# A graph layer on one core: edge steps of 128 with a sum that starts at zero, and a routed stage whose output bias and scaling run one tile later with four scatters in flight

**Profiler page.** How to read it: one execution, slowest core, us unless ns; L and a number is a source line. 1 busy time by engine, 2 the same in 40 slices (tenths; PEclk the granted TensorE clock), 3 DMA queues, 4 the chain that set the end, 5 groups by cost and what they waited for, 6 DMA issues and landing times. The chain is left out here.

```text
span 4690.8 us, 52753 instructions
## 1 busy us (share of the span) xinstructions
PE 3949.6 (84%) x12283; PEld 1911.7 (41%) x12284; DVE 2341.5 (50%) x5095; ACT 627.2 (13%) x1106; POOL 2688.3 (57%) x2828
## 2 busy tenths in 40 slices
PE   4869998978888459999999999999799994888886
PEld 2124444444444223333333333333455552666665
DVE  7874543434444125555555555555444447655554
ACT  5001111111111000000000000000111111244443
POOL 0667777777777327777777777777000003355654
PEclk7569998989998779999999999999899997999999
DMA  0011111111111057777777777777211112366665
GB/s 17 5 65 55 38 46 37 46 37 46 37 46 37 24 213 215 216 216 213 216 215 216 216 211 216 215 214 214 85 58 57 56 63 108 68 113 113 113 113 94
DMA packets 266620, 537.62 MB, mean 115 GB/s; under 512 B 75159, under 2 KB 112791, under 8 KB 264190
## 3 DMA queue, kind: packets, MB, share of 16 engines
q0 software_dynamic: 162560, 392.46, 31.8%
q1 hardware_dynamic: 103934, 143.94, 8.9%
HBM read 431.11 MB, written 105.11 MB: 114 GB/s over the span
## 5 line engine op out<-in xcount | busy, mean ns | idle before, releaser
L868 POOL DMA_INDIRECT rows<-h_dram,idx x1216 | 1164.6, 958 | 436.9 <-issue 285.1
L952 PE MATMUL sums<-rows,onehot 128*128 128x512 f32 x2432 | 1219.6, 621 | 185.5 <-DMA rows<-h_dram,idx 135.3
L541 POOL DMA_INDIRECT recs_dram<-rec,place_i x960 | 933.3, 972 | 306.7 <-issue 306.6
L952 PEld LDWEIGHTS sums<-rows,onehot 128*128 128x128 f32 x2432 | 404.8, 189 | 989.9 <-DMA rows<-h_dram,idx 450.9
L903 DVE TENSOR_TENSOR y<-y,sums 128x512 f32 x608 | 416.7, 685 | 689.0 <-PE sums L952 682.2
L885 DVE TENSOR_SCALAR onehot<-iota_f,dw 128x128 f32<-128x128 f32 x1226 | 369.8, 359 | 0.0
L1036 POOL TENSOR_TENSOR rstd<-mv,half 128x4 f32<-128x4 f32 x16 | 16.1, 1009 | 521.2 <-DVE mv L1057 521.2
L1465 POOL DMA_INDIRECT out<-w,idx_r x136 | 216.7, 1593 | 153.9 <-DMA out<-w,idx_r 133.1
L1043 ACT ACTIVATE pr<-logit 128x32 f32<-128x32 f32 x16 | 3.7, 229 | 2082.2 <-DVE logit L1087 2082.2
L1169 PE MATMUL up<-tT,w 128*128 128x512 f32 x512 | 253.7, 659 | 0.0
L1181 PE MATMUL down<-mix,hT 128*128 128x512 f32 x512 | 231.4, 596 | 5.9 <-ACT hT L1048 5.9
(11 more groups left out here) (287 smaller groups left out, 4848.6 us busy)
## 6 DMA issues: line engine op xcount, KB each, us to landing
rows<-h_dram,idx POOLq DMA_INDIRECT x1216, 3.7
xin<-in_x SPq DMA_DIRECT2D x18, 1024.0 KB, 8.7
recs_dram<-rec,place_i POOLq DMA_INDIRECT x1088
qT_sb<-qT_dram SPq DMA_DIRECT2D x65, 256.0 KB, 4.2
qT_dram<-qT SPq DMA_DIRECT2D x16, 1024.0 KB, 3.9
h_dram<-h_sb SPq DMA_DIRECT2D x16, 1024.0 KB, 5.3
y<-in_x SPq DMA_DIRECT2D x8, 2048.0 KB, 22.5
yn_dram<-dst_w SPq DMA_DIRECT2D x64, 256.0 KB, 2.1
```

The lines of the kernel that those rows point to most:

```text
L541: pool.indirect_dma_start(out=A["recs"][:, :], out_offset=bass.IndirectOffsetOnAxis(ap=T.place[:, c:c + 1], axis=0), in_=T.rec[:, c, :], i ...
L868: pool.indirect_dma_start(out=rows[:, slot, :], out_offset=None, in_=A["h"][:, :], in_offset=bass.IndirectOffsetOnAxis(ap=idx[:, u, c:c + ...
L952: ins = nc.tensor.matmul(sums[:, bank(s), :], onehot[:, bank(s), h, :], rows[:, slot, :], start=(h == 0), stop=(h == 1))
```

**Starting point.**

- time, median: 4704.23 us
- the profiled execution: its own time, and its span: 4692.52 us, 4690.8 us
- mean granted TensorE clock: 0.921 of full speed
- busy over the span: PE 84%, PEld 41%, DVE 50%, ACT 13%, POOL 57%
- nodes stage: first to last matmul of line 952: 1692.5 to 3294.8 us
- window 1650 to 1760 us: POOL busy 25.00 us with 27 instructions, DMA 229 GB/s
- window 2400 to 2800 us: PE 364.25, DVE 209.82, POOL 299.69 us busy, DMA 215 GB/s
- routed stage, window 4100 to 4690 us: PE 474.51, DVE 289.31, ACT 233.38, POOL 340.69 us busy, DMA share 0.61; 124 scatters
- copy of the indices in the routed loop, line 1450: 136 times, mean 746 ns
- scatter in the routed stage: 4.8 us from issue to landing

**Computes.**

```python
xn = layernorm(x)
h  = xn @ weight.T
gnn = segment_sum(edge_weight[:, None] * h[src], dst, num_segments=8192)
mix = linear_attention(xn) @ w_proj + b_proj      # 8 heads
x = x + gnn + mix
t = layernorm(x)
shared = sum over 2 experts of gelu(t @ sw1.T + sb1) @ sw2.T + sb2
routed = sum over the best 2 of 8 experts of p_e * (gelu(t @ rw1[e].T + rb1[e]) @ rw2[e].T + rb2[e])
out = x + shared + routed
```

**Patch.** In the nodes stage a step is one chunk of 128 edges: 36 steps for each pair of node tiles, with one gather, one one-hot matrix, one product and one add each. `y` starts at zero, written half by VectorE and half by ScalarE, and the load of `y` with `x` goes; `x` comes tile by tile beside the attention's operand and is added with the attention product. The projection's bias is added, an eighth of it, to the mixing matrix in the context stage. The ring of gathered rows has 12 slots. In the edges stage tables have 1152 columns in place of 1216 and 608. In the routed stage GpSimd's loop is unrolled and takes its indices straight from `ids`; a scatter has a semaphore of four in turn, and waits for the last three scatters only up to the use before (at the first and last tile of an expert, for all three); `sums_out` and `scaled` are done for tile j-2 in place of j-1, and TensorE's transposes of the next rows stand ahead of those of the hidden tile.

```diff
-MACRO = ROWS // 2
-STEPS = 19
+STEPS = 36
 ALL_STEPS = STEPS * PAIRS
-GRING = 9
-GATHERS = GRING + 2
+GRING = 12
 ARING = 6
...
 # context_stage
-                    nc.vector.tensor_copy(T.mix[:, j, :], m_ps[:, j, :]).then_inc(S["c_dve"], 1)
+                    nc.vector.tensor_tensor(T.mix[:, j, :], m_ps[:, j, :], part[:, :], ALU.add).then_inc(S["c_dve"], 1)
...
 # nodes_stage, sync
+                    sp.dma_start(xs[:, a % 2, :], x4[blk, :, a, :].rearrange("o p d -> p (o d)")).then_inc(S["n_xt"][a % 2], 16)
...
-                for c in range(8):
-                    w = TILES // 8
-                    sp.dma_start(y[:, c * w:(c + 1) * w, :], x3[:, c * w:(c + 1) * w, :]).then_inc(S["n_x"], 16)
...
 # nodes_stage, gpsimd
-                        for c in range(CHUNKS):
-                            slot = c % GRING if c < CHUNKS - 2 else GRING + c % 2
-                            if c % 2 == 0 and c < CHUNKS - 2:
-                                back = (c + 1 - GRING) // 2 if c + 1 >= GRING else c // 2 - GRING // 2 - 1
-                                wait_apart(pool, S["pool_passed"], S["agg_done"], n * STEPS + back + 1 + ARING)
+                        for c in range(STEPS):
+                            slot = c % GRING
+                            if c % 2 == 0 and not (isinstance(n, int) and n == 0 and c + 2 <= GRING):
+                                wait_apart(pool, S["pool_passed"], S["agg_done"], n * STEPS + c + 2 - GRING + ARING)
...
 # nodes_stage, vector
-                    for h in range(2):
-                        c = 2 * s + h
-                        ins = nc.vector.tensor_scalar(onehot[:, bank(s), h, :], T.iota_f[:, :], dw[:, slot, c:c + 1],
-                                                      dw[:, slot, CHUNKS + c:CHUNKS + c + 1], ALU.is_equal, ALU.mult)
-                    ins.then_inc(S["hot"], 1)
+                    nc.vector.tensor_scalar(onehot[:, s % ARING, :], T.iota_f[:, :], dw[:, slot, s:s + 1],
+                                            dw[:, slot, STEPS + s:STEPS + s + 1], ALU.is_equal, ALU.mult).then_inc(S["hot"], 1)
...
-                dve.wait_ge(S["n_x"], 16 * 8)
+                for c in range(8, 16):
+                    w = TILES // 16
+                    nc.vector.memset(y[:, c * w:(c + 1) * w, :], 0.0).then_inc(S["n_zero"], 1)
+                dve.wait_ge(S["n_zero"], 16)
...
-                                nc.vector.tensor_tensor(att[:, :], bias[:, :], o_ps[:, :], ALU.add).then_inc(S["o_sb"], 1)
+                                nc.vector.tensor_tensor(att[:, :], xs[:, i, :], o_ps[:, :], ALU.add).then_inc(S["o_sb"], 1)
...
 # nodes_stage, tensor
-                            for h in range(2):
-                                c = 2 * s + h
...
-                                ins = nc.tensor.matmul(sums[:, bank(s), :], onehot[:, bank(s), h, :], rows[:, slot, :],
-                                                       start=(h == 0), stop=(h == 1))
+                            ins = nc.tensor.matmul(sums[:, s % ARING, :], onehot[:, s % ARING, :], rows[:, s % GRING, :],
+                                                   start=True, stop=True)
...
 # routed_stage, gpsimd
-                    nc.gpsimd.tensor_copy(idx[:, slot, :], T.ids[:, bass.ds(j, 1), :].rearrange("p o i -> p (o i)")).then_inc(S["s_idx"], 1)
-                    wait_apart(pool, S["pool_passed"], S["s_idx"], j + 1)
...
+                def spread(k):
+                    if k > 0:
+                        turn = pool.value_load(T.changed[0:1, k:k + 1], min_val=0, max_val=16)
+                        for back in range(1, min(k, 3) + 1):
+                            older = (k - back) // 4 * 16
+                            pool.wait_ge(S["s_sc"][(k - back) % 4], turn + older if older else 16)
+                    wait_apart(pool, S["pool_passed"], S["s_ob"], k + 1 + 4)
+                    pool.indirect_dma_start(out=A["out"][:, :], out_offset=bass.IndirectOffsetOnAxis(ap=T.ids[:, k, 1:2], axis=0),
+                                            in_=ob[:, k % 4, :], in_offset=None, compute_op=ALU.add).then_inc(S["s_sc"][k % 4], 16)
+                for j in range(SLOT_TILES + LAG):          # LAG is 7, was 5
+                    if j < SLOT_TILES:
+                        fetch(j)
                     if j >= LAG:
+                        spread(j - LAG)
...
 # routed_stage, vector: the order within a tile
+                    if not (isinstance(j, int) and j < 2):
+                        sums_out(j - 2, u + 2, expert(j - 2))
+                    if not (isinstance(j, int) and j == LAST):
+                        rows_low(j + 1, u + 1)
                     if not (isinstance(j, int) and j == 0):
                         h_low(j - 1, u + 3)
...
+                    bias(j, u, e)
                     factor(j, u, e)
-                    bias(j, u, e)
-                    if not (isinstance(j, int) and j == 0):
-                        sums_out(j - 1, u + 3, before)
...
 # routed_stage, scalar
-                    if not (isinstance(j, int) and j == 0):
-                        scaled(j - 1, u + 3)
+                    if not (isinstance(j, int) and j < 2):
+                        scaled(j - 2, u + 2)      # now ahead of the GELU of tile j
...
 # routed_stage, tensor
+                    if not (isinstance(j, int) and j == LAST):
+                        turn(j + 1, u + 1)
                     if not (isinstance(j, int) and j == 0):
                         turn_h(j - 1, u + 3)
-                    if not (isinstance(j, int) and j == LAST):
-                        turn(j + 1, u + 1)
```

More of the change, by code:

```diff
@@ L59 @@
 EPS = 1e-5
-GRING = 9
-GATHERS = GRING + 2
+GRING = 12
 ARING = 6
-BANKS = ARING + 1
-assert (STEPS - 1) % ARING == 0 and (CHUNKS - 2) % GRING == 0
+assert STEPS % ARING == 0 and STEPS % GRING == 0
 def wait_apart(eng, passed, sem, value):
@@ L399, in _ @@
                 link(nc.vector.tensor_scalar(base[:, :], wide[:, 0:ALL_STEPS], float(P), None, ALU.mult))
-                link(nc.vector.tensor_tensor(chunk[:, :], step_f[:, :], wide[:, 1024:1024 + ALL_STEPS], ALU.add))
-                link(nc.vector.tensor_scalar(chunk[:, :], chunk[:, :], 0.0, float(MACRO - 1), ALU.max, ALU.min))
+                link(nc.vector.tensor_tensor(chunk[:, :], step_f[:, :], wide[:, 1536:1536 + ALL_STEPS], ALU.add))
+                link(nc.vector.tensor_scalar(chunk[:, :], chunk[:, :], 0.0, float(ROWS - 1), ALU.max, ALU.min))
@@ L402, in _ @@
                 link(nc.vector.tensor_scalar(tile_f[:, :], wide[0:1, 0:ALL_STEPS], float(TILES - 1), None, ALU.min))
                 nc.vector.tensor_copy(T.tile_of[:, :], tile_f[:, :])
-                nc.vector.tensor_scalar(row_of[:, :, 0], chunk[:, :], 2.0, None, ALU.mult)
-                link(nc.vector.tensor_scalar(row_of[:, :, 1], chunk[:, :], 2.0, 1.0, ALU.mult, ALU.add))
-                rows = row_of[:, :, :].rearrange("p s h -> p (s h)")
                 for g in range(GROUPS):
-                    nc.vector.tensor_scalar(pick[:, g, :], rows, float(g * P), pidx[:, 0:1], ALU.subtract,
+                    nc.vector.tensor_scalar(pick[:, g, :], chunk[:, :], float(g * P), pidx[:, 0:1], ALU.subtract,
@@ L432, in _ @@
                 pe.wait_ge(S["d_dv2"], 1)
-                for lhs, off in ((ones[0:TILES, :], 0), (delta_w[:, :], 1024)):
+                for lhs, off in ((ones[0:TILES, :], 0), (delta_w[:, :], 1536)):
                     for lo in range(0, ALL_STEPS, 512):
@@ L442, in _ @@
                         pe.wait_ge(S["d_tfree"], a)
-                    for lo in range(0, COLS, 512):
-                        hi = min(lo + 512, COLS)
+                    for lo in range(0, ALL_STEPS, 512):
+                        hi = min(lo + 512, ALL_STEPS)
                         for g in range(GROUPS):
@@ L765, in context_stage @@
         inv = sb("inv", [P, K])
+        bias = sb("bias_c", [P, D])
+        part = sb("bias_8", [P, D])
         ctxT = sb("ctxT", [P, K, P])
@@ L811, in nodes_stage @@
         att = sb("att", [P, D])
[L812 to L817, removed]
+        xs = sb("xs", [P, 2, D])
+        idx = sb("idx", [P, 2, STEPS], I32)
+        dw = sb("dw", [P, 2, 2 * STEPS])
+        rows = sb("rows", [P, GRING, D])
+        onehot = sb("onehot", [P, ARING, P])
+        sums = pb("sums", [P, ARING, 512])
         o_ps = pb("o_ps", [P, 512])
@@ L923, in _ @@
                                 nc.vector.tensor_tensor(yn, yn, att[:, :], ALU.add).then_inc(S["n_y"], 1)
+            @block.scalar
+            def _(act):
+                for c in range(8):
+                    w = TILES // 16
+                    nc.scalar.mul(y[:, c * w:(c + 1) * w, :].rearrange("p t d -> p (t d)").rearrange("p (r c) -> p r c", c=P),
+                                  T.iota_f[:, :].unsqueeze(1).broadcast_to([P, w * K, P]), 0.0).then_inc(S["n_zero"], 1)
             @block.tensor
@@ L941, in _ @@
                             back = s - ARING
-                            if 0 <= back and s < STEPS - 1:
```

(63 more changed lines are left out.)

105 lines of the change are left out of this document (41 added, 64 removed).

**Forecast.** GpSimd was taken to bound the nodes stage (gathers) and the routed stage (its loop, then TensorE). Savings of 82 + 33 + 68 = 183 us, less 8 us for stalls, gave 4529 us, range 4480 to 4590.

**Outcome.** The edit saved 3.5% of the run time.

The kernel after takes 4541.31 us (median of 4 runs, 4536.18 to 4543.4) against 4704.49 us before. The ratio is 0.9654, with a 95% interval of 0.9637 to 0.967, so it is faster by 163 us. The profiled execution after has a span of 4534.4 us against 4690.8 us, 156.4 us less; it is 5 us under its median, and the one before is 12 us under its own.

The account below looks back on a forecast made before the run.

Parts of the forecast that it names:

- 64 gathers fewer are worth 82 us: Nodes stage: GpSimd's gathers set the pace at 1.28 us a chunk; 1152 in place of 1216 saves 82 us.
- VectorE has room for nearly twice the adds, at about 1.0 us a chunk: Nodes stage: an add of 0.685 us plus a one-hot matrix of about 0.3 us stays below GpSimd's pace.
- The feared case, 1.5 us a chunk: Nodes stage: VectorE's dependent adds become the limit, costing 250 us, about 4770 us in all; chance of ending slower 0.04.
- Zeroing `y` in place of loading it brings 33 us: Nodes stage opening: GpSimd's standstill of about 37 us shrinks as twelve slots fill during zeroing; about 33 us come back.
- The 16 us for the zeros: Nodes stage opening: zeroing y should take some 16 us, during which the twelve slots fill.
- 8 us go for stalls around the attention products: Nodes stage: 8 us taken off the gain, as VectorE has less room to catch up around the attention products.
- The edges stage moves by 2 or 3 us at most: Edges stage: its time changes by 2 or 3 us at most; nothing entered in the sum.
- GpSimd is the longest loop in the routed stage: Routed stage: GpSimd's 4.76 us a tile falls to about 3.4 us, TensorE then sets 4.25 us; saves 68 us.

**Why the prediction was right, and where it was off.**

The kernel went from 4704.49 to 4541.31 us; 4529 us had been forecast, in a range of 4480 to 4590 us. The main cause of the gain is that GpSimd comes through its list sooner: it sets the pace of the nodes stage and set that of the routed stage. Three parts of the change were put back one at a time. About half of the 163 us is that the nodes stage gathers 1152 times and not 1216: with 64 gathers given back, and nothing else, the kernel took 80 us more. With the load of `y` put back it took 44 us more, as GpSimd stood still behind that load, and with the old routed stage 54 us more. Each of these has an interval of some 8 us to either side. Together they are 178 us; against them stand 8.3 us that were lost ahead of the nodes stage, and the remaining 7 us are no more than the intervals allow. The larger ring of gathered rows was not tried alone.

- **64 gathers fewer are worth 82 us.** Right in mechanism and nearly in size: 80 us by the run just named, 1.25 us for each. TensorE, busy for 1160.6 of 1300 us in that stage, was the other candidate, as it also has 64 products fewer; but the run that gave back the gathers alone, with all products as they are, lost the whole 80 us. In the stretch of the trace the mean interval rose from 1.281 to 1.289 us, which on 1152 gathers gives some 9 us back.
- **VectorE has room for nearly twice the adds, at about 1.0 us a chunk.** Right. On the timeline it mostly takes 1.05 us for a one-hot matrix and an add when nothing holds it, against GpSimd's 1.26 to 1.29 us. With adds half as wide (0.421 us in place of 0.687 us) the kernel saved 162.6 us against 163.2 us. The feared case, 1.5 us a chunk, did not come.
- **Zeroing `y` in place of loading it brings 33 us.** Right in kind, too small: with the load put back the kernel took 44 us more, and GpSimd stood still for 42.81 us. The 16 us for the zeros were right (16.8 us), but the old standstill was misread: about 37 us had been taken, and the trace of the kernel before has 40.07 us in one piece and 3.91 us ahead of it. Next to nothing is to be taken off that, as the ring of twelve slots fills while `y` is zeroed and GpSimd then stands still for 1.22 us twice.
- **8 us go for stalls around the attention products.** Too small, and the place was not shown. In the traces the nodes stage gained 111.9 us. The opening (44 us, by the run) and the 64 gathers (82 us at 1.28 us each) would be 126 us, so some 14 us were given back. The longer mean interval, all through the stage, is 9 to 10 us of it. The rest, and what lengthened the interval, was not tried.
- **The edges stage moves by 2 or 3 us at most.** This step failed. The nodes stage began 8.3 us later than before, and 6.6 us of that had come by the end of the edges stage. The tables there have an entry for each step, and the steps went from 608 to 1152: VectorE's operations on them took 1.36 us in place of 0.79 us, TensorE's two broadcasts ahead of them kept it waiting for 8.14 us in place of 4.67 us, and the comparison with the gathered columns (`pick`) started 6.9 us later. That the gathered columns fell from 1216 to 1152 saved 0.3 us there. The rest of the 8.3 us lies in the context stage, where the load of the projection's weights now stands behind that of the bias, and the first product waited 4.58 us in place of 2.40 us. This is read from the two traces; no run took either apart.
- **GpSimd is the longest loop in the routed stage; without the copy and the loop's registers it needs about 3.4 us, and then TensorE sets the pace at 4.25 us a tile: 136 x 0.5 = 68 us.** The limit before and the new pace were right: with the old GpSimd part put back alone the whole term was lost (107.3 us saved in place of 163.2 us), and the transposes are 4.25 us apart after. GpSimd's own work is then 0.98 us for a gather and 1.59 us for a scatter with gaps of 0.30 us at the shortest, 3.2 us in all, so it has room. The old pace was mis-sized. 590 us over 124 scatters gave 4.76 us, in a window that reaches past the last tile, to where the scatters come one by one, over 5 us apart; over all 136 tiles the transposes were 4.65 us apart before, so the term is 136 x 0.40 = 54 us. With the old routed stage put back the kernel took 54 us more.
- **Not forecast: that this term needs both halves of the change.** With the old GpSimd part and the new order of the other engines the kernel saved 107.3 us, no more than with the whole old stage (109.6 us), since GpSimd's loop alone takes 4.51 us in the steady part. With the new GpSimd part and the old order it saved 136.0 us: half of the term, as TensorE waits 0.57 us a tile ahead of the transposes of the hidden tile and a tile takes 4.43 us in place of 4.25 us. Removing the first limit shows the second, and the reordering only pays once the first is gone.

That the forecast came within 12 us is in part luck, since the errors partly cancel: 33 us was 11 us too small and 68 us was 14 us too large, while the 8 us for stalls were 6 us too small and the sum had nothing for the 8 us ahead of the nodes stage.

What sets GpSimd's rows apart from the transfers: the end of such a row is not the landing of the data. Gathers took 0.96 us on GpSimd and landed 3.7 us after issue. The Trainium skill says the same (Perfetto Trace Analysis, section "DMA Instruction — SWDGE (GPSIMD)"): the profiler's end is where the last of GpSimd's cores has finished generating descriptors, not where the DMA engines have finished moving data. The rows here agree: 0.96 us against 3.7 us.

**What to carry to other kernels.**

Ask of each stage which engine issues at its own fixed interval with no wait that varies; there the number of its instructions gives the time, and work moved to an engine with room costs little. Here 64 fewer gathers on GpSimd brought 80 us, and the 544 more adds on VectorE took back at most the 14 us that the stage gave up for reasons not tried. A gap that has the same length nearly every time (0.83 and 0.88 us here) is likely overhead, whatever releaser the profile names; in this kernel it fell to 0.30 us at the shortest with the loop unrolled and the indices taken in place. When a helper table has an entry for each step, count the steps as well as the work: 608 to 1152 cost some 6 us in a stage that nobody meant to touch.

**What the runs showed of the hardware that was not expected.**

- A gather on GpSimd takes the same time whether VectorE works or not. In the opening of the nodes stage before, while VectorE stood still for 59.72 us, gathers took 0.95 to 0.98 us from the second on; over the whole stage the median is 953 ns both before and after, with VectorE busy for 52% and then 80% of the stretch from 1800 to 3100 us. Only the mean moved there, from 958 to 965 ns. The Trainium skill (SBUF — State Buffer, section "SBUF: two separate sides") tells of a port pair that VectorE and GpSimd lock against each other, so that descriptor generation is held up while VectorE runs an operation in a 2-port mode. The typical gather here shows nothing of that, beside one-hot matrices of 128x128 f32 and adds of 128x512 f32; whether any of these runs in such a mode was not tried, and neither was what made the mean longer.
- VectorE stands still for about 2.5 us or more with nothing to wait for, where its loop over two pairs of node tiles turns, about every 93 us. The kernel after shows it on the timeline, twice in a turn:

```profile
2265.84 0.20 DVE L862 COPY dw<-dst_w 128x72 f32 x1 [2.59 <-issue]
...
2268.89 0.69 DVE L889 TENSOR_TENSOR y<-y,sums 128x512 f32 x1 [2.57 <-issue]
...
2269.89 2.87 PE L942 MATMUL sums<-rows,onehot 128*128 128x512 f32 x4 [2.39 <-DVE onehot L870]
```

  Before the change there was one such standstill in a turn, ahead of the same copy (2.50 us at 1928.86 us), and none ahead of an add: idle time of this kind before the adds grew from 5.0 us to 53.4 us in 1300 us. TensorE feels it (2.39 us), but GpSimd went on with its gathers, 1.26 us apart. The cause was not tried.
- The last four scatters after the change run one by one, 5.4 to 6.7 us apart; before it they were 5.2 to 6.2 us apart. From the last tile's transposes to the end it took 34.1 us, against 31.2 us before: four scatters in flight did not shorten this drain.

```profile
4500.94 1.55 POOL L1451 DMA_INDIRECT out<-w,ids  x1 [0.30 <-issue]
4507.60 1.55 POOL L1451 DMA_INDIRECT out<-w,ids  x1 [5.11 <-DMA out<-w,ids]
4513.35 1.55 POOL L1451 DMA_INDIRECT out<-w,ids  x1 [4.20 <-DMA out<-w,ids]
4518.77 1.55 POOL L1451 DMA_INDIRECT out<-w,ids  x1 [3.87 <-DMA out<-w,ids]
4524.22 1.55 POOL L1451 DMA_INDIRECT out<-w,ids  x1 [3.90 <-DMA out<-w,ids]
```
